# GpSimd copies its own gather indices in two edge stages

**Profiler page.** How to read it: one execution, slowest core, us unless ns; L and a number is a source line. 1 busy time by engine, 2 the same in 40 slices (tenths; PEclk the granted TensorE clock), 3 DMA queues, 4 the chain that set the end, 5 groups by cost and what they waited for, 6 DMA issues and landing times. The chain is left out here.

```text
span 4477.4 us, 78133 instructions
## 1 busy us (share of the span) xinstructions
PE 3422.2 (76%) x22728; PEld 2501.8 (56%) x22728; DVE 2252.6 (50%) x6165; ACT 1458.2 (33%) x4662; POOL 1823.5 (41%) x1962
## 2 busy tenths in 40 slices
PE   6577777677777678799867877877777877778679
PEld 4455656565656566688634444444444444446668
DVE  4445454545555467566534444444444444455732
ACT  5122222222222136233223333333333333323612
POOL 3555555555555421111244444444444444442134
PEclk9677777877777789899877788777777787788889
DMA  6332323323233346323222222222222222233611
GB/s 191 104 81 78 80 78 81 81 77 80 79 80 81 82 122 193 105 83 89 84 76 66 64 66 68 62 64 67 66 64 64 63 68 66 64 82 91 182 39 49
DMA packets 330288, 375.91 MB, mean 84 GB/s; under 512 B 179374, under 2 KB 236790, under 8 KB 329946
## 3 DMA queue, kind: packets, MB, share of 16 engines
q0 software_dynamic: 89712, 230.26, 18.7%
q1 hardware_dynamic: 238666, 140.84, 12.3%
q10 hardware_dynamic: 1696, 2.62, 0.2%
HBM read 310.75 MB, written 62.84 MB: 83 GB/s over the span
## 5 line engine op out<-in xcount | busy, mean ns | idle before, releaser
L1971 POOL DMA_INDIRECT e_rows<-tab,e_ix x804 | 759.8, 945 | 1036.4 <-ACT e_ix L2016 832.3
L581 POOL DMA_INDIRECT e_rows<-tab,e_ix x805 | 760.9, 945 | 697.4 <-ACT e_ix L689 477.2
L982 PE MATMUL e_pU<-e_ohp,e_rows 128*128 128x128 f32 x3340 | 589.5, 334 | 182.5 <-issue 176.1
L2221 PE MATMUL e_pU<-e_msg,e_oh 128*32 128x128 f32 (+1 forms) x6672 | 523.6, 334 | 232.6 <-issue 228.1
L982 PEld LDWEIGHTS e_pU<-e_ohp,e_rows 128*128 128x128 f32 x3340 | 541.3, 245 | 231.8 <-issue 225.9
L2151 DVE TENSOR_TENSOR e_msg<-e_pW,e_rows 128x256 f32<-128x256 f32 x417 | 176.2, 423 | 911.2 <-remote 632.9
L2221 PEld LDWEIGHTS e_pU<-e_msg,e_oh 128*32 128x32 f32 x6672 | 285.8, 119 | 452.4 <-issue 396.7
L2207 PE MATMUL e_pW<-e_w,e_hT 64*128 64x256 f32 x1668 | 384.5, 501 | 60.4 <-DVE e_msg L2153 24.3
L2153 DVE TENSOR_TENSOR e_msg<-e_pW,e_rows 128x384 f32<-128x384 f32 x834 | 421.5, 547 | 0.0
L695 ACT CAST e_ohT<-e_pT 64x640 bf16<-64x640 f32 x167 | 114.4, 685 | 934.9 <-remote 629.2
L2036 ACT COPY e_us<-e_pU 96x512 f32<-96x512 f32 x139 | 80.8, 581 | 756.7 <-PE e_pU L2221 427.2
(11 more groups left out here) (453 smaller groups left out, 5900.2 us busy)
## 6 DMA issues: line engine op xcount, KB each, us to landing
e_rows<-tab,e_ix POOLq DMA_INDIRECT x1609
xnT<-f_xnT SPq DMA_DIRECT2D x25, 250.0 KB, 3.2
e_xk<-xnT SPq DMA_DIRECT2D x25, 250.0 KB
xnT<-b_xT SPq DMA_DIRECT2D x25, 250.0 KB, 3.0
m_xnT<-xnT SPq DMA_DIRECT2D x25, 250.0 KB
xnT<-m_xT SPq DMA_DIRECT2D x25, 250.0 KB, 2.7
ffn_norm<-xnT SPq DMA_DIRECT2D x25, 250.0 KB
tab<-f_hrow SPq DMA_DIRECT2D x25, 227.5 KB
```

Of the source, the lines that this page charges most:

```text
L581: nc.gpsimd.indirect_dma_start(out=rows[:, s, j, :], out_offset=None, in_=env["tab0"], in_offset=bass.IndirectOffsetOnAxis(ap=at[:, j:j + ...
L982: nc.tensor.matmul(pU[:, s % 2, 2 * W * k:2 * W * (k + 1)], rows[:, s, j, 128 * k:128 * k + 128], ohp[:, s % 3, j, 2 * k:2 * k + 2, :], st ...
L1971: nc.gpsimd.indirect_dma_start(out=rows[:, r % PER, j, :], out_offset=None, in_=env["tab1"], in_offset=bass.IndirectOffsetOnAxis(ap=at[:, ...
L2221: last = nc.tensor.matmul(u8[:, 0:8:2, :] if c == 0 else u8[:, 1:2 + 2 * c:2 * c, :], oh[:, r % 2, ST * i + j, c, :], m[:, 0:4, :] if c == ...
```

**Starting point.**

- median of 3 runs: 4477.2 us (4467.09 to 4481.52)
- the profiled execution: 4479.51 us, span 4477.4 us
- mean granted TensorE clock: 0.817
- PE busy: 3422.2 us (76%)
- DVE busy: 2252.6 us (50%)
- ACT busy: 1458.2 us (33%)
- POOL busy: 1823.5 us (41%)
- gathers, first stage (L581): 805 of 945 ns mean, idle before them 697.4 us
- gathers, second stage (L1971): 804 of 945 ns mean, idle before them 1036.4 us

**Computes.**

```python
# layer 0: attention over edges
h = (x @ W).reshape(N, H, C)
e = leaky_relu(a_src[src] + a_dst[dst], 0.2)
alpha = softmax of e over the edges of one dst
out = segment_sum(h[src] * alpha[:, :, None], dst, N)
# layer 1: tensor-product messages
w = silu(edge_scalars @ fc_w1 ...) @ fc_w2 ...
xg0, xg1 = y0[edge_src], y1[edge_src]
mids = concat(w_a*xg0*ea0, w_b*sum(xg1*ea1), w_c*xg0*ea1, w_d*ea0*xg1)
agg = segment_sum(mids, edge_dst, n)
```

**Change tried.** The copy of a group's indices, and the wait for the free slot ahead of it, move from ScalarE's program into GpSimd's, right ahead of the group's gathers. The wait's value for a given group is the same as before. GpSimd still waits for the copy's semaphore before it reads the indices.

```diff
@@ edges0, gpsimd @@
                         else:
                             at = ix[:, s, :]
+                            hold(pool, s_acc, g - SLOTS + 1)
+                            nc.gpsimd.tensor_copy(ix[:, s, :], srcI[:, bass.ds(g * GT, GT)]).then_inc(s_ix, 1)
                             hold(pool, s_ix, g - SLOTS + 1)
@@ edges0, scalar @@
-                    def stage(g, s, lo):
-                        if lo >= SLOTS:
-                            hold(act, s_acc, g - SLOTS + 1)
-                            nc.scalar.copy(ix[:, s, :], srcI[:, bass.ds(g * GT, GT)]).then_inc(s_ix, 1)
...
-                        if hi <= GROUPS - 4:
-                            stage(g + 3, (s + 3) % SLOTS, lo + 3)
@@ edges1, gpsimd @@
                         else:
                             at = ix[:, r % PER, :]
+                            hold(pool, s_msg, PAIRS * (g - PER + 1))
+                            nc.gpsimd.tensor_copy(ix[:, r % PER, :], srcI[:, bass.ds(g * T1, T1)]).then_inc(s_ix, 1)
                             hold(pool, s_ix, g - PER + 1)
@@ edges1, scalar @@
-                    def stage(g, s, lo):
-                        if lo >= PER:
-                            hold(act, s_msg, PAIRS * (g - PER + 1))
-                            nc.scalar.copy(ix[:, s, :], srcI[:, bass.ds(g * T1, T1)]).then_inc(s_ix, 1)
...
-                        if hi <= GROUPS1 - 4:
-                            stage(g + 3, (q + 3) % PER, lo + 3)
```

**Predicted.** The prediction took the gathers' start, through VectorE's remote waits in the second edge stage, as what can matter. It counted 27 us there and nothing for the first stage: 4477 - 27 = 4450 us, range 4350 to 4515 us.

**Outcome.** The kernel now needs 2.8% less time.

The changed kernel takes 4350.66 us (median of 8 runs, 4336.34 to 4353.77) against 4476.62 us for the kernel before, measured beside it (8 runs, 4464.44 to 4483.49). The ratio is 0.9717, with a 95% interval from 0.9702 to 0.9732: 126 us less. The profiled execution took 4349.34 us, its span is 4347.6 us, the mean granted TensorE clock 0.835.

What follows compares the result with a forecast made beforehand.

Steps and rivals of the forecast that it cites:

- ScalarE's 54 us of copies will not come off the end: Both edge stages: ScalarE's index copies total 54 us, but nearly all of that is idle time moved, so no gain.
- GpSimd has room for the copy: Second stage's steady stretch: GpSimd waited 746.8 us for ScalarE's copy, so it can take the copy on.
- The gap from the messages to the gathers falls from 2.4 to about 1 us in the second stage: Second stage: gathers start 2.36 us after VectorE's last messages; the gap was estimated to become about 1 us.
- saving of up to 150 us: Second stage: VectorE's 116 remote waits could each end about 1.3 us earlier, if they follow the gathers in flight.
- the 27 us that were counted of it: Second stage: the part of the possible 150 us saving that entered the forecast, called a fifth.
- the wait may begin earlier too, and only change its place: Second stage: VectorE's remote wait might also begin earlier, so that only its place changes; no size of its own.
- Nothing for the first stage: First edge stage: counted as zero gain in the forecast.
- Gathers straight behind one another would lengthen the other engines' waits: Slower case: 116 remote waits grow by 0.5 us, giving about 4535 us; chance of slower by over 0.3%: 0.27.

**Why the prediction was right about the direction and wrong about the size and the place.**

**The main cause.** In the first edge stage gathers in flight hold TensorE up, and the change moved their start by half a step, to where a hold-up costs less. Leaving out four of five gathers takes the first stage to 971 us in both kernels, from 1495.6 us before and 1363.0 us after the change; holding GpSimd to the old start with one more wait gave back 2.3 of the gain's 2.8%. That a hold-up costs less there is read from the traces below and not from a run of its own. The whole gain of 126 us is the first stage's 132.6 us; the second stage became 4 us longer.

**How it looks in the trace.** A flight is the time from a group's first gather to the end of its last on GpSimd. In the kernel before, a flight meets the sums. In this part of its timeline the gathers run from 1023.22 to 1029.15 us. TensorE's sums go out in ones and twos, with gaps that no semaphore explains ("issue"), until 1030.82. VectorE's reduce of the logits starts only at 1031.06, 7.8 us behind the logits' last recorded matmul (1023.23), and ScalarE's copy of the transposes at 1031.13. The trace has the logits' semaphore counted up at 1030.94 and the transposes' at 1031.01. VectorE, late by then, makes the next one-hots late (they end at 1036.64), and the transposes that read them start at 1036.79, after 2.83 us of idle time for which the row itself names no semaphore.

```profile
1020.77 0.95 POOL L581 DMA_INDIRECT e_rows<-tab,e_ix  x1 [0.30 <-issue]
...
1023.03 0.20 PE L972 MATMUL e_pE<-e_dw,e_ohT 64*128 64x12 bf16 x2 [0.48 <-issue]
1023.22 0.94 POOL L581 DMA_INDIRECT e_rows<-tab,e_ix  x1 [1.50 <-issue]
...
1026.35 0.47 PE L982 MATMUL e_pU<-e_ohp,e_rows 128*128 128x128 f32 x2 [0.49 <-issue]
...
1027.96 0.39 PE L982 MATMUL e_pU<-e_ohp,e_rows 128*128 128x128 f32 x2 [1.14 <-issue]
...
1028.21 0.95 POOL L581 DMA_INDIRECT e_rows<-tab,e_ix  x1 [0.30 <-issue]
...
1029.39 0.39 PE L982 MATMUL e_pU<-e_ohp,e_rows 128*128 128x128 f32 x2 [1.04 <-issue]
...
1030.82 1.65 PE L982 MATMUL e_pU<-e_ohp,e_rows 128*128 128x128 f32 x6 [0.43 <-issue]
1031.06 0.22 DVE L811 TENSOR_REDUCE e_lg<-e_pE 128x20 f32<-128x60 f32 x1 [6.60 <-remote]
1031.13 0.69 ACT L695 CAST e_ohT<-e_pT 64x640 bf16<-64x640 f32 x1 [8.20 <-remote]
...
1036.79 0.61 PE L963 MATMUL e_pT<-ident,e_oh 128*64 128x128 f32 x2 [2.83 <-issue]
```

In the changed kernel a flight of the same length (1020.03 to 1026.01 us) meets the last matmuls of the denominators and the five short ones of the logits. The one-hots are ready by then (VectorE made them at 1023.76), so the transposes follow at once and the sums run without a gap from 1028.04.

```profile
1018.11 0.94 POOL L583 DMA_INDIRECT e_rows<-tab,e_ix  x1 [0.30 <-issue]
...
1020.03 0.97 POOL L583 DMA_INDIRECT e_rows<-tab,e_ix  x1 [0.78 <-POOL e_ix L580]
...
1023.16 0.21 PE L967 MATMUL e_pE<-e_dw,e_ohT 64*128 64x12 bf16 x2 [0.99 <-issue]
1023.76 0.48 DVE L488 TENSOR_TENSOR e_oh<-window,dst_rel 128x320 f32<-128x320 f32 x1
...
1025.06 0.95 POOL L583 DMA_INDIRECT e_rows<-tab,e_ix  x1 [0.31 <-issue]
1025.32 0.17 PE L967 MATMUL e_pE<-e_dw,e_ohT 64*128 64x12 bf16 x1 [1.95 <-issue]
...
1027.83 0.22 DVE L806 TENSOR_REDUCE e_lg<-e_pE 128x20 f32<-128x60 f32 x1 [3.19 <-PE e_pE L967]
...
1028.04 3.41 PE L977 MATMUL e_pU<-e_ohp,e_rows 128*128 128x128 f32 x20
```

Such hold-ups are not fewer. Counted from the traces as stretches of over 3 us in which TensorE's gaps without a semaphore (over 0.1 us each) follow one another within 1.5 us, there are 58 with a mean of 7.1 us before, 55 with a mean of 6.7 us after, and 4 with one gather of five.

They do not come with every flight, but with those that start close behind another. Of the flights that start within 1.6 us of the end of the one before, 52 of 54 meet a hold-up, of the others 5 of 106; after the change 50 of 51 and 4 of 109. Both flights shown are of the close kind, with the end of the one before as their first row. Whether the closeness makes the hold-up or follows from it no run separates. It is not the whole condition either: in 1600 us of the second stage there are 40 hold-ups before and 75 after, and behind its first groups no flight starts within 3 us of another.

What fell is what follows from a hold-up. Ahead of the sums TensorE is idle 29.2 us instead of 182.5; its waits for one-hots ahead of the transposes fall from 125.8 to 66.5 us, and VectorE's idle time ahead of the logits from 448.6 to 268.1 us. TensorE's busy time in the stage fell by 81 us, at a higher granted clock; the last section says what that clock is worth.

Point by point:

- **"ScalarE's 54 us of copies will not come off the end": right in the main.** With those copies put back on ScalarE beside GpSimd's, the kernel still had a ratio of 0.9753 to the kernel before (0.9717 without them), a difference of about 16 us, with intervals that touch.
- **"GpSimd has room for the copy": right.** It takes 187 ns a group, and GpSimd still waited 625.4 us in a stretch of 1600 us of the second stage.
- **"The gap from the messages to the gathers falls from 2.4 to about 1 us in the second stage": right, 1.19 us.** But the saving of up to 150 us that was hung on it did not come, nor did the 27 us that were counted of it (called a fifth, which would be 30): the stage went from 1849.8 to 1853.8 us. The sentence that the wait may begin earlier too, and only change its place, describes it. Behind the messages of the slot owner (the group that had the row buffer before) the gathers start 13.9 us sooner (1.19 instead of 15.1 us, means from the traces), about one step of 13.4 us. Against the step's rhythm they hardly moved: before, they started a median 2.4 us behind the end of the messages that last ended, mostly a later group's. They still meet the same matmuls, the stage's sums, whose gaps over 0.1 us were 201 us before and 232 us after (from the traces, 2300 to 3900 us of each kernel).
- **"Nothing for the first stage": the step that failed.** The prediction put this stage at zero without a reason and asked of no wait there what a new start of the gathers would do; it measured 132.6 us, the whole gain. The step there was 9.0 us, and the gathers' start moved by 4.3 us, half a step (from 9.3 to 5.0 us behind the end of the slot owner's sums). Held back to the old time by one more wait, GpSimd gave back 2.3 of the 2.8%. With the copy left on ScalarE but moved to the head of its step, the kernel had 1.7 of the 2.8%.
- **"Gathers straight behind one another would lengthen the other engines' waits": no.** In the first stage GpSimd's pause between two groups' gathers fell in the mean from 3.1 to 2.2 us, yet the close flights, with which the hold-ups come, stayed about as many (54 and 51): they were there before the change.

What it is in a flight that holds TensorE up stays open. The gaps look as if TensorE lacked instructions: no semaphore ends them, and in the stretch of the kernel before shown above two matmuls start every 1.4 to 1.6 us. The Trainium skill says in "Runtime: NRT & Kernel Launch", section "Instruction fetch mechanics", that an engine's sequencer fetches its program in blocks by a DMA queue of its own, at a cost that is mostly hidden. The traces speak against such a fetch here: both have packets of the instruction queues elsewhere, but none between 215 and 1498 us before and none between 214 and 1383 us after, nearly the whole stage. Late semaphores alone do not explain the gaps between matmuls of one group, since the program waits for nothing there.

**What to carry to other kernels.**

Look for what an engine does while a gather is in flight, not only for whether the rows come in time: here they were asked for about three steps ahead of their use, and yet the moment of their start was worth most of 2.8%. When a step's length and the shift of a start are known, ask where in the step the flight will lie: here a shift by about a whole step won nothing, one by half a step 132.6 us. Look also for flights that follow one another closely, since the hold-ups of the first stage came with those. To tell relieved work from moved time, give the relieved engine its work back and hold the moved engine to its old time; each is a few lines.

**What the runs showed of the hardware.**

Gathers whose packets fill 28% of the DMA engines' time (kernel before, 900 to 1200 us) went with a stage of 1495.6 us, against 971.4 us with one gather of five. From 400 to 1000 us (all lines: TensorE busy, weight loads, VectorE, ScalarE, GpSimd with counts; then granted clock, DMA share, GB/s) TensorE started 2981 matmuls in the kernel before, 3246 in the changed one, and 4632 in the changed one with one gather of five, in this order:

```profile
400.00:1000.00 600.00, 434.37 (x2981) 363.50 (x2978) 303.03 (x874) 149.20 (x312) 319.18 (x338) 0.79 0.30 80
```

```profile
400.00:1000.00 600.00, 438.50 (x3246) 367.86 (x3244) 333.71 (x961) 157.35 (x271) 365.37 (x443) 0.83 0.33 88
```

```profile
400.00:1000.00 600.00, 527.17 (x4632) 463.06 (x4631) 470.61 (x1372) 225.03 (x386) 122.25 (x211) 0.95 0.13 32
```

The granted clock, a mean over its two levels of 1.2 and 2.4 GHz, rises with it from 0.79 to 0.83 and 0.95, and the mean matmul of the sums gets shorter, 334, 314 and 288 ns. The clock goes with the hold-ups: it fell to 1.2 GHz in 56 of the 58 before and in 51 of the 55 after, while TensorE started few matmuls; besides these it fell 31 times in the stage before and 12 times after. What this is worth can be estimated from the traces. Twenty sums without a gap between them took a median 2.40 us at the upper level and 4.47 us at the lower, and TensorE's busy time at the lower level fell from 478 to 307 us in the stage. By these figures the higher clock is worth about 79 us (171 us times 1 - 2.40/4.47), nearly all of the 81 us by which TensorE's busy time fell; the rest of the stage's gain is idle time. No run here held the clock fixed, so this split is not shown by an experiment.
